# A two-layer decoder on one core: another order of the steps in the overlapped mixture, self-attention, cross attention and grouped attention

## What was changed

The keys of the four tables are replaced, and with them the order in which each engine issues the same steps. Nothing else in the file differs. The first scores of g1 (`sc` 0) came after the last out projection of x1 (`out` 7) and now come before it; the last two scores of g1 (`sc` 6, 7) stood on either side of its first tail transpose (`xat` 0) and now both stand ahead of it; self-attention's fifth batch and the scores of x1 behind it also change places.

```diff
 F0_TIMES = {
     "pe": {
-        "hg": (None, 0.32, 5.36, 7.08, 13.18, 14.9, 16.62, 18.34, 24.44, 26.16, 27.88, 29.6, 31.33, 35.23, 36.96,
+        "hg": (None, 0, 6.35, 4.63, 12.45, 14.17, 15.89, 17.61, 19.34, 23.25, 26.06, 27.78, 31.69, 36.69, 39.51,
...
 A1_TIMES = {
     "pe": {
-        "xt": (56.66, 62.45, 76.2, 88.53, 114.52, 128.52, 139.1, 157.18),
+        "xt": (54.32, 63.38, 81.75, 93.05, 107.48, 124.89, 140.96, 153.21),
...
-        "out": (73.74, 87.56, 101.21, 127.55, 137.96, 152.35, 174.57, 183.53),
+        "out": (74.12, 91.06, 105.99, 120.37, 139.99, 151.24, 169.54, 177.24),
...
 X1_TIMES = {
     "pe": {
-        "lt": (83.22, 99.96, 113.33, 140.11, 154.9, 169.11, 183.8, 196.19),
+        "lt": (81.9, 99.65, 114.99, 133.91, 148.9, 163.44, 177.09, 190.18),
...
-        "sc": (107.37, 112.51, 120.45, 125.7, 132.26, 139.25, 148.36, 154.09, 162.64, 168.3, 177.44, 182.71,
-            190.17, 195.37, 204.22, 209.84),
+        "sc": (105.17, 110.55, 115.26, 121.68, 128.96, 134.06, 143.66, 149.33, 158.24, 163.59, 172, 177.52, 183.46,
+            188.76, 197.18, 201.97),
...
-        "out": (121.27, 136, 149.33, 163.46, 178.26, 196.34, 205.9, 219.98),
+        "out": (123.8, 134.88, 150.15, 164.41, 179.43, 190.93, 203.99, 216.77),
...
 G1_TIMES = {
     "pe": {
-        "xt": (209.24, 231.34),
+        "xt": (202.79, 227.59),
...
-        "sc": (222.16, 229.36, 234.86, 242.42, 253.55, 259.57, 268.77, 280.26),
+        "sc": (215.39, 221.49, 228.79, 238.79, 244.78, 252.75, 260.16, 267.63),
...
-        "pv": (232.05, 245.86, 250.73, 263.28, 270.15, 275.64, 282.73, 289.47),
-        "wo": (258.5, 260.95, 263, 274.16, 285.54, 287.01, 289.2, 293.87),
-        "xat": (279.06, 297.43),
-        "gate": (281.63, 301.49),
+        "pv": (224.77, 240.77, 246.16, 255.87, 262.14, 269.01, 274.71, 281.09),
+        "wo": (254.12, 255.6, 259.28, 266.15, 278.73, 279.61, 280.48, 285.49),
+        "xat": (271.82, 289.04),
+        "gate": (273.62, 293.1),
```

More of the change, by code:

```diff
@@ L148 @@
     "pe": {
-        "hg": (None, 0.32, 5.36, 7.08, 13.18, 14.9, 16.62, 18.34, 24.44, 26.16, 27.88, 29.6, 31.33, 35.23, 36.96,
[L150 to L154, removed]
+        "hg": (None, 0, 6.35, 4.63, 12.45, 14.17, 15.89, 17.61, 19.34, 23.25, 26.06, 27.78, 31.69, 36.69, 39.51,
+            41.23, 42.95, 44.68, 51.51, 49.78, 56.38, 60.29, 63.53, 69.16, 67.17, 75.49, 72.4, 80.03, 78.31, 85.06,
+            91.33, 97.93),
@@ L155 @@
+        "y": (8.07, 9.17, 10.26, 11.35, 21.06, 22.15, 24.97, 29.5, 30.6, 33.41, 34.51, 35.6, 38.42, 46.4, 47.49,
+            48.58, 53.23, 54.47, 58.11, 59.2, 62.29, 66.07, 71.03, 74.4, 77.21, 82.05, 87.9, 88.99, 94.06, 95.16,
+            100.07, 102.41),
     },
     "act": {
-        "silu": (0, 4.67, 7.31, 9.03, 15.12, 16.84, 18.57, 20.29, 26.38, 28.11, 29.83, 31.55, 33.27, 37.18, 38.9,
-            42.81, 44.53, 48.44, 51.26, 54.07, 56.89, 60.67, 62.67, 67.65, 69.53, 73.97, 78.3, 81.22, 85.32, 91.72,
-            95.15, 97.81),
+        "silu": (3.87, 1.95, 8.3, 6.58, 14.4, 16.12, 17.84, 19.56, 21.28, 25.19, 28.01, 29.73, 33.64, 38.64, 41.46,
+            43.18, 44.9, 46.62, 53.45, 51.73, 58.33, 62.24, 65.48, 71.11, 69.11, 77.44, 75.1, 81.97, 80.25, 87,
+            93.96, 99.88),
@@ L160 @@
     },
     "dve": {
[L162 to L166, removed]
+        "act": (4.52, 3.88, 8.95, 9.59, 15.05, 16.77, 18.49, 22.38, 24.79, 26.29, 30.82, 32.78, 36.05, 39.3, 42.11,
+            43.83, 49.67, 49.04, 54.31, 55.54, 58.99, 63.03, 66.13, 72.14, 71.22, 78.09, 77.15, 82.63, 84.69,
+            89.22, 95.9, 100.53),
@@ L167 @@
+        "acc": (10.49, 12.67, 23.47, 31.45, 34.73, 36.92, 47.72, 50.3, 56.17, 60.52, 67.39, 75.72, 83.37, 90.48,
+            96.83, 103.73),
     },
@@ L170 @@
     "pe": {
-        "xt": (56.66, 62.45, 76.2, 88.53, 114.52, 128.52, 139.1, 157.18),
-        "qkv": (57.91, 63.69, 78.07, 92.19, 119.63, 129.62, 142.39, 165.41),
[3 rows of a table removed]
-        "out": (73.74, 87.56, 101.21, 127.55, 137.96, 152.35, 174.57, 183.53),
+        "xt": (54.32, 63.38, 81.75, 93.05, 107.48, 124.89, 140.96, 153.21),
+        "qkv": (55.56, 65.25, 83.14, 96.25, 109.73, 127.54, 142.15, 155.69),
[3 rows of a table added]
+        "out": (74.12, 91.06, 105.99, 120.37, 139.99, 151.24, 169.54, 177.24),
     },
     "act": {
[7 rows of a table removed]
[7 rows of a table added]
     },
     "dve": {
-        "stats": (54.43, 54.71, 55.66, 55.94, 107.49, 107.21, 111.36, 111.64),
-        "mv": (54.99, 55.16, 56.58, 57.27, 110.66, 107.77, 111.92, 112.09),
-        "var": (55.34, 55.5, 57.11, 58.5, 111.2, 108.12, 113.32, 113.48),
[10 rows of a table removed]
-        "nmx": (64.66, 75.37, 87.52, 101.39, 125.89, 139.2, 154.58, 173.62),
-        "rz": (67.9, 77.88, 89.67, 103.54, 127.91, 140.33, 156.42, 176.23),
-        "y": (75.02, 88.05, 102.94, 128.07, 138.51, 152.85, 175.07, 184.92),
+        "stats": (51.96, 52.94, 52.41, 51.74, 105.17, 105.39, 107.46, 105.72),
+        "mv": (52.29, 53.28, 52.83, 52.18, 105.61, 107.68, 107.8, 106.14),
+        "var": (52.63, 53.75, 53.16, 52.73, 105.94, 107.91, 109.47, 107.36),
[10 rows of a table added]
+        "nmx": (65.95, 73.11, 91.81, 103.63, 117.58, 140.78, 151.42, 166.57),
+        "rz": (68.71, 75.26, 93.95, 106.04, 122.69, 141.64, 155.07, 168.36),
+        "y": (74.62, 91.91, 107.08, 120.87, 140.49, 151.75, 170.03, 177.74),
     },
     "pool": {
-        "rstd": (55.55, 56.12, 57.33, 58.71, 111.65, 108.34, 113.53, 114.1),
-        "res": (75.42, 88.46, 103.34, 128.47, 138.91, 153.25, 175.47, 185.32),
+        "rstd": (52.84, 54.51, 53.4, 53.95, 106.16, 108.43, 109.69, 107.87),
+        "res": (75.02, 92.31, 107.48, 121.27, 140.89, 152.15, 170.44, 178.14),
     },
@@ L211 @@
     "pe": {
[14 rows of a table removed]
-        "out": (121.27, 136, 149.33, 163.46, 178.26, 196.34, 205.9, 219.98),
[14 rows of a table added]
+        "out": (123.8, 134.88, 150.15, 164.41, 179.43, 190.93, 203.99, 216.77),
     },
     "act": {
[11 rows of a table removed]
[11 rows of a table added]
     },
     "dve": {
-        "stats": (76.22, 88.9, 103.79, 128.92, 140.05, 154.74, 175.92, 187.14),
-        "mv": (78.04, 89.24, 104.12, 129.25, 141.66, 155.08, 176.39, 188.48),
-        "var": (78.27, 89.47, 104.35, 129.48, 141.89, 156.58, 176.62, 188.71),
[12 rows of a table removed]
-        "res": (122.67, 137.87, 150.91, 164.85, 179.8, 197.65, 207.22, 221.29),
+        "stats": (75.47, 92.76, 108.84, 121.72, 141.34, 152.6, 170.88, 181.89),
+        "mv": (77.04, 93.09, 109.36, 122.57, 141.74, 152.94, 171.22, 182.23),
+        "var": (77.78, 93.32, 109.59, 123.31, 141.97, 153.17, 171.45, 182.55),
[12 rows of a table added]
+        "res": (125.21, 136.19, 151.52, 166, 181.56, 192.25, 205.31, 218.25),
     },
     "pool": {
-        "rstd": (78.48, 89.68, 104.57, 129.7, 142.1, 156.79, 176.83, 189.1),
[3 rows of a table removed]
+        "rstd": (78, 93.54, 110.24, 123.52, 142.18, 153.38, 171.66, 183.03),
[3 rows of a table added]
     },
@@ L267 @@
     "pe": {
[12 rows of a table removed]
-        "xat": (279.06, 297.43),
-        "gate": (281.63, 301.49),
[12 rows of a table added]
+        "xat": (271.82, 289.04),
+        "gate": (273.62, 293.1),
     },
     "act": {
-        "xt": (210.06, 236.37),
-        "yt": (214.5, 240.36),
-        "q": (218.2, 244.95),
-        "k": (220.09, 251.64),
-        "v": (222.39, 257.85),
-        "p": (227.51, 224.51, 229.59, 226.01, 235.17, 232.17, 235.77, 233.67, 239.76, 237.66, 243.15, 241.65,
-            248.34, 246.84, 248.94, 250.14, 258.45, 256.35, 260.55, 259.05, 265.33, 263.83, 269.61, 268.11, 273.19,
-            271.41, 276.49, 274.99, 284.18, 282.6, 286.37, 284.87),
@@ L292 @@
-        "pt": (228.99, 228.11, 231.57, 230.19, 237.06, 239.16, 241.05, 244.35, 243.75, 246.24, 245.64, 249.54,
-            252.33, 255.75, 261.15, 261.75, 262.63, 263.23, 266.91, 267.51, 270.21, 270.81, 273.79, 274.39, 277.09,
-            277.69, 279.28, 280.48, 286.97, 287.57, 288.45, 289.05),
-        "xat": (279.88, 300.84),
+        "xt": (203.62, 229.75),
+        "yt": (207.9, 233.22),
+        "q": (211.59, 237.16),
+        "k": (213.49, 239.39),
+        "v": (215.61, 252.77),
+        "p": (219.23, 217.74, 222.23, 219.86, 230.73, 226.48, 229.26, 227.87, 236.19, 231.77, 238.9, 234.31,
+            243.16, 241.77, 246.02, 243.65, 250.89, 248.39, 253.75, 251.38, 258.98, 257.59, 260.87, 255.71, 264.8,
+            262.85, 269.23, 266.86, 272.06, 270.67, 275.72, 274.33),
@@ L296 @@
+        "pt": (221.25, 221.74, 224.29, 223.69, 236.68, 230.24, 238.23, 233.82, 240.99, 235.7, 245.04, 237.74,
+            249.8, 245.53, 254.24, 250.4, 257.1, 253.26, 259.51, 255.22, 262.36, 260.38, 265.77, 266.37, 268.25,
+            268.74, 273.24, 273.84, 278.35, 278.95, 279.83, 280.7),
+        "xat": (272.64, 292.44),
     },
     "dve": {
-        "stats": (185.77, 221.58),
-        "mv": (187.42, 222.76),
-        "var": (188.32, 223.51),
-        "xn": (189.16, 227.22),
```

(16 more changed lines are left out.)

## The program it belongs to

```python
x = x + _L0_attn_ref(_layernorm(x), ...)          # bidirectional state-space layer
x = x + _L0_xattn_ref(_layernorm(x), ctx, ...)    # 16 heads, 77 context tokens
x = x + _L0_ffn_ref(_layernorm(x), ...)           # f0: mixture, 8 experts, top 2
x = x + _L1_attn_ref(_layernorm(x), ...)          # a1: one score matrix per batch, banded multiplier, softmax
x = x + _L1_xattn_ref(ctx, _layernorm(x), ...)    # x1: 8 heads, 64 wide, 77 + 128 keys
x = x + _L1_ffn_ref(_layernorm(x), ...)           # g1: conv, 16-head attention, layernorm, gate; f1: 8 experts, all of them
```

## The kernel as it stood

| what | value |
|---|---|
| median of three runs | 710.06 us (708.35 to 710.71) |
| profiled execution | 709.9 us, span 708.0 us |
| busy: PE, DVE, ACT, POOL | 637.7, 463.8, 431.2, 244.6 us |
| PE busy from 410 to 510 us (ten windows of 10 us added) | 99.55 us |
| first transpose of g1 on the chain | 498.73 us |
| last add of the gate (DVE small L1281) on the chain | 585.26 us |

### Profiler output for the unedited kernel

The page is one execution under the profiler, slowest core; times in us unless marked ns, Lnnn a source line. Parts: engine busy times, 40 slices in busy tenths (PEclk is TensorE's granted clock), DMA queues, the critical chain, the costliest instruction groups (busy, mean ns, idle before and its releaser), DMA issues.

```text
span 708.0 us, 12918 instructions
## 1 busy us (share of the span) xinstructions
PE 637.7 (90%) x4686; PEld 447.8 (63%) x4686; DVE 463.8 (66%) x1001; ACT 431.2 (61%) x995; POOL 244.6 (35%) x204
## 2 busy tenths in 40 slices
PE   5988888888888898799999999999989969999994
PEld 2435665555556777555667687777656647777773
DVE  6888999999998798554477756564476852114113
ACT  4978989989894467322247476665577734333331
POOL 1049879889787243100012211111234530000000
PEclk9989999999999799889999999999989999999998
DMA  8023332232310380000000000000000000000000
GB/s 245 28 83 111 98 114 83 98 99 97 104 60 1 152 352 2 2 0 1 1 1 1 1 1 2 1 1 1 1 1 2 2 2 0 1 1 16 1 1 15
DMA packets 14801, 31.59 MB, mean 45 GB/s; under 512 B 2339, under 2 KB 5267, under 8 KB 14227
## 3 DMA queue, kind: packets, MB, share of 16 engines
q1 hardware_dynamic: 14739, 30.77, 13.1%
HBM read 29.98 MB, written 0.79 MB: 43 GB/s over the span
## 4 chain that ended last, share of the span: by engine, by line
PE 59%; issue 13%; ACT 12%; DVE 12%; POOL 3%; DMA 0%; POOLq 0%; DVEq 0%; ACTq 0%
PE ps L1745 50%; ACT ps L1552 4%; ACT w_f L1563 3%; DVE arena L873 3%; PE ps L1841 3%; ACT arena L1552 1%; PE ps L2003 1%; ACT arena L1563 1%; PE ps L2276 1%; PE ps L2156 1%; DVE ps L866 1%; PE ps L2157 1%; DVE arena L1257 1%; PE ps L1924 1%; POOL arena L1433 1%
## 5 line engine op out<-in xcount | busy, mean ns | idle before, releaser
L1745 PEld LDWEIGHTS ps<-w_f,arena 128*128 128x128 f32 (+2 forms) x1064 | 110.0, 172 | 45.6 <-issue 35.9
L1745 PE MATMUL ps<-w_f,arena 128*128 128x128 f32 (+2 forms) x1064 | 117.9, 278 | 3.4 <-DVE arena L1269 1.5
L873 DVE TENSOR_TENSOR_SCAN arena<-ps,w_f 128x1024 f32<-128x1024 f32 x48 | 107.6, 2271 | 1.8 <-issue 1.5
L1601 ACT ACTIVATE arena<-ps 128x512 f32<-128x512 f32 (+4 forms) x140 | 66.6, 504 | 47.5 <-PE ps L1745 18.9
L1738 ACT ACTIVATE arena<-ps,cols 128x512 f32<-128x512 f32 x64 | 43.6, 686 | 64.3 <-PE ps L1745 64.3
L1841 PE MATMUL ps<-consts,arena 128*128 128x128 f32 x384 | 56.9, 280 | 24.0 <-ACT w_f L1563 14.5
L1745 PE MATMUL ps<-arena 77*32 77x128 f32 (+7 forms) x808 | 72.1, 345 | 1.5 <-issue 0.7
L1096 DVE SCALAR_TENSOR_TENSOR arena<-ps,arena 128x128 f32<-128x128 f32 x64 | 18.0, 344 | 81.1 <-PE ps L1745 81.1
L1841 PEld LDWEIGHTS ps<-consts,arena 128*128 128x128 f32 x384 | 43.3, 142 | 42.6 <-ACT w_f L1563 21.7
L1745 PE MATMUL ps<-x_kv_input_t,w_f 128*128 128x512 f32 x128 | 66.4, 604 | 0.3 <-DVE small L1281 0.3
L1563 ACT ACTIVATE w_f<-ps,c_by_token 128x256 f32<-128x256 f32 x144 | 58.4, 471 | 12.5 <-PE ps L1841 11.9
(11 more groups left out here) (285 smaller groups left out, 1234.5 us busy)
## 6 DMA issues: line engine op xcount, KB each, us to landing
w_f<-b_c_rows SPq DMA_DIRECT2D x48, 256.0 KB, 3.2
w_f<-in_w_f SPq DMA_DIRECT2D x1, 4548.0 KB
arena<-b_c_rows SPq DMA_DIRECT2D x16, 256.0 KB, 3.4
w_f<-in_w_f SPq DMA_DIRECT2D x1, 3072.0 KB, 10.2
rows<-in_rows SPq DMA_DIRECT2D x1, 1216.0 KB, 11.6
w_m<-in_w_x SPq DMA_DIRECT2D x1, 1024.0 KB, 13.1
w_m<-in_w_m SPq DMA_DIRECT2D x1, 576.0 KB, 5.7
residual<-in_x SPq DMA_DIRECT2D x2, 256.0 KB, 3.1
```

Of the source, the lines that this page charges most:

```text
L873: dve.tensor_tensor_scan(HB[n % RING].rearrange("p c n -> p (c n)")[:, way], decay[:, way], added[:, way], 0.0, ALU.mult, ALU.add).then_in ...
L1601: act.activation(dst, src, func, **k).then_inc(*L_["act"].did(step, n))
L1745: return pe.matmul(out_, lhs, rhs, start=start, stop=stop, **k)
```

## Timing with the edit

Slower: a run takes 0.70% more time than it did.

The changed kernel takes 715.22 us (median of 20 runs, 711.0 to 717.45), the kernel before 709.34 us (median of 20, 708.2 to 711.32). The ratio is 1.0070, with a 95% interval of 1.0053 to 1.0087: slower by 0.7%, where faster was forecast. The profiled execution took 715.28 us, with a span of 713.3 us.

The account below looks back on a forecast made before the run. The prediction took TensorE to bound the overlapped stretch, so only its idle time and the clock lost behind it could be won: 710.1 - 3.3 (idle) - 1.4 (clock) = 705.4 us, range 700.5 to 710.5 us.

Parts of the forecast that it names:

- holes of the old trace: TensorE's idle places between 390 and 560 us in the kernel before, counted as 1.61 + 2.70 + 2.26 = 6.57 us.
- The case for the other side: A moved step heads TensorE's queue before its operand is ready, opening a second hole: 715.6 us; slower by over 0.3%, chance 0.14.
- the hole at 510 us: First softmax of the grouped attention, nothing else queued on TensorE: 2.70 us idle, granted clock 0.72; the last out projection fills part.
- half of 6.57 us of idle time: TensorE's idle time between 390 and 560 us, half of it taken as won back: 3.3 us.
- 1.4 us of clock: In the hole at 510 us: the 0.72 clock costs up to 2.8 us; a shorter hole may keep half, 1.4 us.
- the closing chain: Last batch's out projection, layernorm, transpose and gate, at 570 us: 5.42 us of TensorE idle, needed by every order, none counted.
- From 410 to 510 us: TensorE is busy for all but half a microsecond in this stretch, so a new order can't shorten anything there.
- the scores that moved ahead of the last projection: Grouped attention's first scores stand ahead of cross attention's last out projection, so that projection fills part of the 510 us hole.

## Afterwards

### Why the prediction was wrong

**What made the kernel slower.** At the start of the mixture each unit passes from TensorE (hidden product) to ScalarE (`silu`) to VectorE (a multiplication, which frees the unit's banks for the hidden product two units on). In the new order ScalarE's first `silu` of the mixture is that of unit 1 instead of unit 0. The load of its table (1.28 us) stands ahead of that `silu` in ScalarE's in-order queue, so it starts when the product of unit 1 has ended, at 307.45 instead of 304.48 us. It then lies in TensorE's path, as does the chain of unit 1, since TensorE now takes product 3 ahead of product 2: TensorE idles 2.82 us, and runs the next products at 1.2 instead of 2.4 GHz (granted clock 0.50 instead of 1.00). From hidden product 1 to the first output product it takes 11.75 instead of 5.81 us, 5.94 us more; the kernel as a whole lost 715.22 - 709.34 = 5.88 us. With only the first four units put back into ascending order the changed kernel took 708.5 us; with only these swaps put into the kernel before, that took 716.32 us; with only the `silu` of unit 0 moved back ahead, it took 709.56 us, TensorE idled 1.48 us, and the clock stayed at 1.00. That is the cause, shown from both sides: the late load made 1.34 us of the idle time, the exchange of products 2 and 3 (with the order of the multiplications) the rest, and behind the whole 2.82 us the clock fell.

**The sum ran over the holes of the old trace only.** The prediction said that a new order can give back TensorE's idle time, and counted the idle time of the kernel before between 390 and 580 us. To the stretch from 300 to 360 us, 60.00 us busy of 60, it gave no term at all: that failed. TensorE idled 2.82 us there in the changed kernel. That a stretch is full tells that the old order covers its waits; it doesn't tell that another order does. In the kernel before, ScalarE's table load ran beside hidden product 1, and the slack was small: the multiplication of unit 0 ended at 307.27 us, and hidden product 2, which waits for it, started at 307.35 us. The diff moved precisely this. The exchange was in the diff, in the first entries of the mixture's table (`silu` 3.87, 1.95 where it was 0, 4.67); it should have been followed on all three engines as far as the first units go, since nothing else is queued there to fill a wait.

**The case for the other side had the right size and too small a chance.** The prediction's sentence for a slower kernel was a moved step that stands at the head of an in-order queue before its operand is ready, with 2.70 us of idle time and 2.8 us of clock: 715.6 us. Measured were 2.82 and 3.12 us in the head and 715.22 us for the kernel. The mechanism was right in part: product 3 did stand at the head of TensorE's queue too early, but 1.34 us of the wait and the clock behind it came by ScalarE's queue, where the step had a table load in front of it. That the size fits is luck, since it was taken from the hole at 510 us, another wait at another place. It was given 0.14, and the prediction named no place in the diff where it would happen.

**The expected gain was mis-sized too.** The prediction took half of 6.57 us of idle time, and 1.4 us of clock, as gain: 4.7 us. With the first four units put back into ascending order, the new order is 0.8 us faster than the kernel before, and the interval of the ratio reaches 1.0000. From 510 to 570 us TensorE's idle time is 60.00 - 55.65 = 4.35 us there, against 60.00 - 54.74 = 5.26 us before. These are the two windows, of the kernel before and of the new order with these units put back:

```profile
510.00:570.00 60.00, 54.74 (x695) 38.40 (x694) 45.96 (x98) 44.72 (x116) 26.21 (x30) 0.94 0.01 2
```

```profile
510.00:570.00 60.00, 55.65 (x706) 37.67 (x706) 45.20 (x106) 46.33 (x119) 25.15 (x30) 1.00 0.01 2
```

The hole at 510 us was cut up, and most of its time came back as smaller waits for ScalarE's and VectorE's steps (the longest in this stretch took 1.0 us, before 2.1 us). The clock was kept there (1.00 instead of 0.94), as the prediction hoped. So of the 4.7 us that were forecast, 1.84 us had been won when the last transpose ahead of the gate started. Half of what was won by the last transpose ahead of the gate is then lost behind it: that transpose starts at 577.98 instead of 579.82 us, 1.84 us sooner, but the gate's last add at 584.38 instead of 585.26 us, only 0.88 us sooner. Between them stand six rows of hidden products, in the kernel before and in the new order with the first four units put back:

```profile
580.70 3.73 PE L1745 MATMUL ps<-x_kv_input_t,w_f 128*128 128x512 f32 x6
```

```profile
578.86 4.69 PE L1745 MATMUL ps<-x_kv_input_t,w_f 128*128 128x512 f32 x6
```

0.96 us more for the same rows: the closing chain leaves TensorE idle in both orders (3.27 and 3.26 us ahead of that transpose), and what stands behind it runs partly at the lower clock (in the windows from 576 to 580 and from 580 to 584 us 0.91 and 0.66 before, 0.50 and 0.65 in the new order with these units put back). In the changed kernel itself these rows took 5.07 us.

**What was right.** From 410 to 510 us the new order changes little: TensorE is busy 99.55 us of 100 before and 99.25 us after. From 510 to 530 us its idle time fell from 2.70 to 1.76 us, and its clock stayed at 1.00. The prediction put this down to the scores that moved ahead of the last projection; no run moved them alone, so that is not shown.

**What stays open.** Of the 20 executions of the changed kernel 6 took 711.0 to 711.9 us and 14 took 714.0 to 717.5 us. The granted clock, taken over the whole execution, was 0.972 or 0.973 in the six and 0.963 to 0.970 in the others. By an estimate from spans and clocks, (1 - 0.968) x 713.3 = 22.8 us of full-speed clock were missing in the traced execution and (1 - 0.972) x 709.0 = 19.9 us in the shortest: about 3 us less, the size of the clock's share, and with useless matmuls in place of the wait the kernel took 711.79 us. So the clock probably didn't fall behind this wait in every execution; but the one trace of the changed kernel shows it down, and that it stayed up at this place in the six is not shown. The kernel before has two such groups: of the 25 executions beside the experiments 12 took 709.8 to 711.5 us at a clock of 0.969 or 0.970 and 13 took 708.2 to 709.3 us at 0.972 to 0.975, and its trace is one of 0.969. So how often the kernel before lost its clock at 510 us, and with it what the forecast of 1.4 us of clock was worth, stays open too.

### What to carry to other kernels

When steps are put in another order, look first at the places that are full because a wait is just covered, above all the first steps of a stage, where no other work is queued: write down the queues of every engine for the first few units, with table loads, and see which step each engine now waits for. The first activation with a new function should be one whose input is there early, since its table load waits with it. An idle time of TensorE should be priced twice, once as itself and once as the work behind it at half clock, which may come in some executions and not in others; cutting one long hole into pieces may win back only the second part.

### What the runs showed of the hardware

The clock cost more than the wait. Behind an idle time of 2.82 us the granted clock was 0.50 from 312 to 316 us, in the changed kernel and in the kernel before with the swapped units; behind one of 1.48 us at the same place it was 1.00, and with useless matmuls in place of the wait it was 1.00 too, which made the whole kernel 3.43 us faster than with TensorE idle. These are single traces of each kernel; six of the 20 executions of the changed kernel were shorter by some 4 us, and may have kept the clock. The two levels are 1.2 and 2.4 GHz. The Trainium skill, in "TensorE: Matmul & The Clock Gate", section "What's actually happening", says that "the default state is throttled, and activity releases the throttle"; the run with the added matmuls agrees with this, by its clock of 1.00.

A change of the activation table took 1.28 us, in all six kernels, and the first `silu` of the changed kernel started 308.75 - (307.45 + 1.28) = 0.02 us after its end. The Trainium skill, in "ScalarE: Activation LUTs", section "What ACT_TABLE_LOAD costs", gives about 1283 ns for the load and about 1380 ns for a drain, 2.66 us in all. The load agrees with the 1.28 us here; a drain shows in no row. ScalarE had been idle for 5.64 us ahead of this load, but near the start of the kernel before a load stands between two activations: one ends at 10.60 + 0.25 = 10.85 us, the load starts at 10.87 us, and the next activation at 12.16 us. There the whole switch took 1.31 us and not 2.66 us, and the measurement decides.
